# Causal mask of the big attention: from a product on TensorE to an addition on VectorE

### Which function is being tuned?

```python
q = (query @ w_q + b_q).reshape(B_, T_, NUM_HEADS, HEAD_SIZE)
k = (query @ w_k + b_k).reshape(B_, T_, NUM_HEADS, HEAD_SIZE)
v = (query @ w_v + b_v).reshape(B_, T_, NUM_HEADS, HEAD_SIZE)
logits = jnp.einsum('bthd,bThd->bhtT', q, k) * jax.lax.rsqrt(jnp.float32(HEAD_SIZE))
...
logits = logits - 10000000000.0 * (1.0 - mask)
weights = jax.nn.softmax(logits, axis=-1)
attn = jnp.einsum('bhtT,bThd->bthd', weights, v).reshape(B_, T_, NUM_HEADS * HEAD_SIZE)
out = attn @ w_o + b_o
```

### What does the change do?

The mask products go. The query's scale is negated, so the scores in PSUM are negated scores. VectorE adds a mask of +1e30 above the diagonal block's diagonal (zero elsewhere) to them and takes the row minimum in one operation, which also writes the masked scores to SBUF; that minimum is the negated row maximum. A short memset stands ahead of the operation. ScalarE's exponential reads the masked scores from SBUF, with a scale of -1. GpSimd makes the mask tile once at the start of the stage, and VectorE waits for it before its first work of the stage.

```diff
-    scale = float(1.0 / np.sqrt(np.float32(DH0)))
+    scale = -float(1.0 / np.sqrt(np.float32(DH0)))
...
+        late = c.sb("big_late", [P, T], ctx=ctx)
+        filled_mark = c.sb("big_filled_mark", [P, 2, NT], ctx=ctx)
+        masked = c.sb("big_masked", [P, 2, T], ctx=ctx)
...
                 nc.tensor.matmul(c.bank[:, bank, 0:width], qT[:, slot, i * P:width], kT[:, slot, 0:width],
-                                 start=True, stop=False)
-                nc.tensor.matmul(c.bank[:, bank, i * P:width], c.ident_bf[:, :], c.causal[:, :],
-                                 start=False, stop=True).then_inc(s_filled.sem, 1)
+                                 start=True, stop=True).then_inc(s_filled.sem, 1)
...
-                nc.scalar.activation(probs[:, i, 0:width], c.bank[:, S0 + i % 2, 0:width], ACT.Exp,
-                                     bias=neg_max[:, slot, i:i + 1],
+                nc.scalar.activation(probs[:, i, 0:width], masked[:, i % 2, 0:width], ACT.Exp,
+                                     bias=neg_max[:, slot, i:i + 1], scale=-1.0,
                                      accum_out=total[:, slot, i:i + 1]).then_inc(exp_done.sem, 1)
...
                 dve.wait_ge(s_filled.sem, s_filled.at(u, i + 1))
-                nc.vector.tensor_reduce(neg_max[:, slot, i:i + 1], c.bank[:, S0 + i % 2, 0:(i + 1) * P],
-                                        axis=AX.X, op=ALU.max, negate=True).then_inc(max_ready.sem, 1)
+                width = (i + 1) * P
+                nc.vector.memset(filled_mark[:, slot, i:i + 1], 0.0)
+                nc.vector.tensor_tensor_reduce(masked[:, i % 2, 0:width], c.bank[:, S0 + i % 2, 0:width], late[:, T - width:T],
+                                               1.0, 3e38, ALU.add, ALU.min, neg_max[:, slot, i:i + 1]).then_inc(max_ready.sem, 1)
...
+            dve.wait_ge(late_ready.sem, late_ready.at(0, 1))
             norm.moments(dve, 0)
...
             pool.sem_inc(head_added.sem, 2)
+            nc.gpsimd.memset(late[:, :], 0.0).then_inc(late_filled.sem, 1)
+            pool.wait_ge(late_filled.sem, late_filled.at(0, 1))
+            nc.gpsimd.affine_select(out=late[:, T - P:T], in_=late[:, T - P:T], compare_op=ALU.is_ge, fill=-MASKED,
+                                    base=0, pattern=[[-1, P]], channel_multiplier=1).then_inc(late_ready.sem, 1)
             norm.pool(pool, 0)
```

More of the change, by code:

```diff
@@ L450, in build_big_attention @@
     wo_loaded = [c.counter(f"big_wo_loaded{p}", 16) for p in range(2)]
+    late_filled = c.counter("big_late_filled", 1)
+    late_ready = c.counter("big_late_ready", 1)
     bo_loaded = c.counter("big_bo_loaded", 16)
@@ L754, in build_big_attention @@
     y_added.end(B)
-    bo_loaded.end(1)
+    for s in (bo_loaded, late_filled, late_ready):
+        s.end(1)
     for s in (*w_loaded, *wo_loaded):
```

### Where does the old version spend its time?

The page is one execution under the profiler, slowest core; times in us unless marked ns, Lnnn a source line. Parts: engine busy times, 40 slices in busy tenths (PEclk is TensorE's granted clock), DMA queues, the critical chain, the costliest instruction groups (busy, mean ns, idle before and its releaser), DMA issues. The chain is left out here.

```text
span 3863.4 us, 59724 instructions
## 1 busy us (share of the span) xinstructions
PE 3546.8 (92%) x23540; PEld 2152.1 (56%) x23540; DVE 1805.0 (47%) x5895; ACT 1094.6 (28%) x2238; POOL 270.1 (7%) x323
## 2 busy tenths in 40 slices
PE   8989899995799999559999998999997998899998
PEld 5656566663466665336666555444444665544444
DVE  4544445445365564446556434333335554333333
ACT  2323233331054454014454442000001444200000
POOL 0000000001011121101101000000000000000000
PEclk9999999997699998569999778999998998999999
DMA  2111111110000000010000001112210001012121
GB/s 68 44 41 44 38 48 43 43 43 8 13 2 2 2 2 2 6 42 1 2 2 2 1 2 57 30 32 44 32 14 13 2 2 53 9 30 45 31 32 31
DMA packets 35522, 92.30 MB, mean 24 GB/s; under 512 B 7012, under 2 KB 12260, under 8 KB 32744
## 3 DMA queue, kind: packets, MB, share of 16 engines
q1 hardware_dynamic: 32232, 80.82, 8.8%
q0 software_dynamic: 3072, 8.39, 0.7%
HBM read 69.93 MB, written 2.10 MB: 19 GB/s over the span
## 5 line engine op out<-in xcount | busy, mean ns | idle before, releaser
L2103 DVE CUSTOM_DVE_ANT_0 splat_added<-bank,splat_mask 128x384 f32<-128x384 f32 (+3 forms) x512 | 230.7, 488 | 203.0 <-PE bank L1799 201.5
L2103 DVE CUSTOM_DVE_ANT_0 differential_added<-bank,differential_mask 128x384 f32<-128x384 f32 (+3 forms) x512 | 231.7, 488 | 154.9 <-PE bank L1799 148.3
L1799 PE MATMUL bank<-splat_k_strip,splat_q_strip 32*128 32x128 f32 (+7 forms) x1024 | 279.5, 499 | 6.3 <-DVE splat_tops L2103 5.7
L1799 PE MATMUL bank<-differential_k_strip,differential_q_strip 32*128 32x512 f32 (+3 forms) x1024 | 263.7, 495 | 12.8 <-DVE differential_q_rows L2103 12.0
L1828 PE MATMUL bank<-differential_top_strip,differential_k_strip 32*128 32x512 f32 (+3 forms) x1024 | 271.6, 490 | 0.0
L1828 PE MATMUL bank<-splat_q_strip,splat_k_strip 16*128 16x512 f32 (+7 forms) x1024 | 271.1, 468 | 0.0
L696 DVE COPY big_pT<-bank 128x128 f32<-128x128 f32 (+3 forms) x256 | 125.7, 491 | 290.1 <-PE bank L546 289.0
L523 PE MATMUL bank<-x_normed_T,big_w 128*128 128x512 f32 x512 | 251.8, 617 | 0.0
L1901 ACT ACTIVATE splat_pT<-bank 128x512 f32<-128x512 f32 (+1 forms) x384 | 188.7, 524 | 212.5 <-PE bank L1828 209.8
L2594 ACT ACTIVATE moe_silu<-bank 128x512 f32<-128x512 f32 x64 | 38.2, 597 | 738.9 <-PE bank L2489 738.9
L1901 ACT ACTIVATE differential_pT<-bank 128x512 f32<-128x512 f32 (+1 forms) x384 | 185.6, 525 | 190.3 <-PE bank L1828 189.3
(11 more groups left out here) (377 smaller groups left out, 6861.8 us busy)
## 6 DMA issues: line engine op xcount, KB each, us to landing
big_w<-in_big_w SPq DMA_DIRECT2D x64, 449.0 KB, 3.2
moe_w<-in_moe_w SPq DMA_DIRECT2D x16, 1248.0 KB, 5.6
moe_rep<-moe_softT SPq DMA_DIRECT2D x128, 128.0 KB
big_wo<-in_big_wo POOLq DMA_DIRECT2D x64, 128.0 KB, 2.3
moe_sw<-in_moe_shared SPq DMA_DIRECT2D x2, 1088.0 KB, 5.4
x_resid<-in_x SPq DMA_DIRECT2D x1, 2048.0 KB, 8.3
out<-x_resid SPq DMA_DIRECT2D x1, 2048.0 KB, 7.5
splat_pT<-in_splat_pos SPq DMA_DIRECT2D x1, 1024.0 KB, 7.1
```

The lines of the kernel that those rows point to most:

```text
L1799: last = nc.tensor.matmul(bank[:, at:at + (i + 1) * P], queries[rows, i * P:(i + 1) * P], keys[rows, 0:(i + 1) * P], start=True, stop=True)
L2103: last = nc.vector.tensor_tensor_reduce(scratch, bank[:, at:at + width], mask[:, T - width:T], 1.0, -3e38, ALU.add, ALU.max, top)
```

### What were the times without the change?

| | us |
|---|---|
| time, median of 3 runs (lowest, highest) | 3861.7 (3861.38, 3867.76) |
| the profiled execution's own time | 3865.12 |
| its span | 3863.4 |
| TensorE busy with products (share of the span) | 3546.8 (92%) |
| VectorE busy | 1805.0 (47%) |
| ScalarE busy | 1094.6 (28%) |
| mask products of the big attention, 256 of 219 ns | 56.1 |
| row maxima of the big attention, 256 of 488 ns | 120.8 |

### What was expected?

TensorE was taken to bound the big attention; of 0.24 us saved a turn, VectorE's longer work left 0.04 to 0.10 us, 3 to 6 us in all, with 1 us for the mask: 3858 us, range 3849 to 3868 us.

### Did it help?

The kernel needs nearly the same time, 0.41% less.

The change made the kernel faster by 0.4%: 3850.08 us (median of 6 runs, 3845.32 to 3854.92) against 3865.2 us for the kernel before (median of 6 runs, 3861.38 to 3868.47). The ratio is 0.9959, with an interval of 0.9947 to 0.9971, so 15.1 us went.

What follows compares the result with a forecast made beforehand.

Steps and rivals of the forecast that it cites:

- The price of a mask product: Big attention on TensorE: each of four mask products a turn takes about 0.06 us of the path, 0.24 us a turn.
- The price of VectorE's longer work: After a turn's last score product: marker and accumulator read add 0.14 us, perhaps 0.2 us, to TensorE's path, less 0.06 us.
- The wait that it rested on: TensorE's transposes waiting for VectorE's normalised row tile 2: 3.7 us lost in 240 us, some 0.2 us a turn.
- TensorE as the bound: Big attention stage: TensorE holds it, with almost no idle time.
- The delay by V's bank: Slower case: longer VectorE chain delays V's bank release and row tile 1's transposes; 0.15 us a turn, 10 us, 3872 us.
- Making the mask on GpSimd: Ahead of the first row statistics: making the new mask costs 1 us once, a guess with no row behind it.
- the prediction's upper bound of 15 us for the mask products: Big attention on TensorE: removing the mask products saves 0.24 us in each of 64 turns, 15 us at most.

### Why was the prediction right in its range and wrong in its size?

**The main cause.** TensorE holds the big attention, and the four mask products of a turn cost it more than their own columns. With the mask products taken away alone, all else as before (the diagonal blocks then go unmasked), a turn took 12.40 us instead of 12.76 and the kernel 3848.98 us, against 3867.74 us for the kernel before beside it; with the whole change it was also 12.40 us, and 3850.08 us. With the mask products put back beside VectorE's fused operation it was 12.76 us again, and 3868.0 us. In a full turn the gain is TensorE's alone.

**The price of a mask product was the step that failed first.** Each float32 product stands in the trace as two passes, each a weight load and a product. The prediction took the price from the start of the mask product to the start of the next one, 0.06 us, four times 0.24 us a turn. In the trace of before, the instruction starts show a second part: a load of float32 weights takes 0.11 us before the next load can start, and with 128 bf16 columns in front of it only 0.06 us of that is covered. So the product behind runs late in its second pass: its start-to-start step was 0.27 us where the products after it had 0.22 us. That is the 1.95 us against 1.89 us for the same eight products. Three of the four mask products cost 0.11 us each; the fourth, ahead of transposes, cost 0.06 us; together 0.39 us. Halving the columns of the mask products left the turn at 12.76 us and the step from load to load at 0.11 us. That rules out a price by columns, and the loads fit it.

**The price of VectorE's longer work was the second step that failed.** The prediction added the records of the marker and the accumulator read, 0.14 us, to the wait of the transposes for the normalised rows and took back 0.14 to 0.20 us of the gain. The durations were right, and the sum was not: records on VectorE overlap. From the start of the maximum to the start of the normalising it was 0.79 us before, 0.80 us after, and 0.80 us with the mask products taken away alone. From the start of the score product, so with the marker ahead of the operation counted in, it was 1.91, 1.87 and 1.86 us: beside the kernel that only lost its mask products the change added 0.01 us, and it is shorter than before, as no mask product stands in between. The last turn of a batch, which has no projections of a next head, is where VectorE's work shows: 11.47 us after against 11.40 us with the mask products taken away alone, four times in the kernel. There TensorE waited 0.96 us for copied transposes and 1.13 us for normalised rows, against 0.91 and 1.11 us.

**The wait that it rested on was read from the wrong place.** The prediction spread the 3.7 us that TensorE lost to the normalised rows in 240 us over the turns, as 0.2 us each. The stretch holds a change of batch. In the kernel before, the transposes' products from 300 to 440 us, all in full turns, have no idle time with a releaser, those from 440 to 475 us, at the end of a batch, have 2.4 us, and those from 475 to 500 us, at the start of the next, the other 1.3 us. The first two of these:

```profile
L546 PE MATMUL bank<-ident,big_probs x110: 272/273/280, 299.8 to 437.4; 128*128 128x128 f32 x110
its engine sat idle before it (us, times) until:
who waited for it (us, times):
```

```profile
L546 PE MATMUL bank<-ident,big_probs x14: 272/272/329, 440.2 to 451.1; 128*128 128x128 f32 x14
its engine sat idle before it (us, times) until:
  DVE big_probs L692: 2.4, 2
```

In a full turn nothing waited there: before, the normalising of row tile 2 ended at 411.34 us and the weight load of its transposes started at 411.50 us, behind the output product. The change narrowed this room from 0.16 to 0.08 us (404.27 and 404.35 us) and did not use it up.

**What held.** TensorE as the bound held: from 260 to 490 us it was busy with products for 219.51 of 230 us after the change. The delay by V's bank, which the prediction named as part of the way to a slower kernel, did turn up, but at 0.04 us a turn, and from TensorE coming earlier, not from VectorE being later: the kernel without mask products and with VectorE's old work shows the same step of 0.47 us in place of 0.43 us in that projection. It leaves 0.39 - 0.04 = 0.35 us a turn, where 0.36 us was measured. Making the mask on GpSimd was put at 1 us as a guess: the first normalised rows start at 13.78 us, against 12.96, 13.06 and 13.23 us in the three kernels without that mask (the one before, and those with the mask products taken away or halved), so it cost 0.55 to 0.82 us.

**Where the sum went.** There are 13 full turns in each of 4 batches: 52 x 0.36 = 19 us, and the shorter last turns (11.47 us instead of 11.71) give 1 us more. The stage gained 15.7 us. About 4 us were given back around the changes of batch: from the last-but-one head's output product of a batch to the first one of the next. For these three stretches, first of before, then of after, the rows give the window, its length, the busy time of TensorE's products and of its weight loads, of VectorE, ScalarE and GpSimd, then the granted clock, the DMA share and GB/s:

```profile
224.60:269.60 45.00, 36.74 (x147) 21.95 (x145) 17.28 (x53) 12.39 (x27) 2.17 (x3) 0.89 0.09 26
447.10:491.80 44.70, 36.44 (x147) 21.83 (x145) 17.29 (x53) 12.39 (x27) 2.17 (x3) 0.89 0.08 26
669.40:713.80 44.40, 36.14 (x146) 21.67 (x145) 17.28 (x53) 12.39 (x27) 2.17 (x3) 0.92 0.09 27
```

```profile
219.90:266.50 46.60, 38.35 (x138) 23.02 (x137) 17.26 (x69) 12.67 (x27) 2.17 (x3) 0.85 0.08 25
439.10:483.90 44.80, 36.40 (x138) 21.63 (x137) 17.28 (x69) 12.67 (x27) 2.17 (x3) 0.89 0.09 26
656.50:703.10 46.60, 38.48 (x138) 23.15 (x137) 17.26 (x69) 12.67 (x27) 2.17 (x3) 0.85 0.09 25
```

They take 138.0 us together instead of 134.1 us, at a granted clock of 0.85, 0.89 and 0.85 instead of 0.89, 0.89 and 0.92. With the mask products taken away alone they take 46.5, 44.7 and 46.5 us at 0.85, 0.89 and 0.85, so VectorE's new work isn't needed for it. With the mask products put back beside the fused operation one of the three was long too: 44.9, 44.6 and 47.1 us at 0.89, 0.89 and 0.86.
**The net, and what was luck.** 3858 us was forecast as likeliest and 3850.08 us measured, inside the range of 3849 to 3868 us, but near its edge; an effect of 4 us was expected and one of 15 us came. The prediction held the kernel likeliest within 0.2%, with a chance of 0.27 for what happened. That the time lay inside the range is in part luck: the forecast was counted from 3861.7 us, the median of three runs, and with three more runs the kernel before stood at 3865.2 us. From 3861.7 us, 15.1 us less would have been 3846.6 us, below the range. That the prediction's upper bound of 15 us for the mask products meets the 15.1 us is chance as well: it was 64 turns of 0.24 us, and the trace has 52 full turns of 0.36 us and 1 us more, less what the changes of batch took.

### What carries over to other kernels?

A short product between wide ones cost TensorE here about twice its own columns (0.11 us against 0.06); the rest fits the weight load behind it, which it is too short to cover. Read the price from the same products with and without it in front of them, over the whole group, not from one start to the next. Records of small operations on VectorE did not add up to a delay here; what counts is from the start of the operation to the start of the one that TensorE waits for. And an idle time in a stretch is to be laid to the turns only when a stretch of full turns alone shows it too.

### What did the runs show of the hardware?

Halving the mask products from 128 to 64 columns saved nothing where the next weights were still being loaded: the product behind started 0.03 us earlier, the pass after that no earlier, and a turn took 12.76 us either way. The Trainium skill, in "TensorE: Matmul & The Clock Gate", section "Back-to-back issue gap", says that the step of pairs of load and product is set by both; the trace agrees, with 0.11 us for a mask product whose own columns take 0.06 us.

The marker and the accumulator read around the fused operation of VectorE added 0.01 us to the chain, from the score product to the normalising, although their records have 0.14 us. The Trainium skill, in "VectorE: DVE Perf Modes", section "The DRAIN you can't avoid", says that the next operation waits until the pipe is empty, and that one that isn't held back starts earlier. The trace shows the earlier start: the accumulator read and the reciprocal at 403.66 us, with the fused operation's record ending at 403.73 us.

The exponential from SBUF was slower than from PSUM, 722 against 687 ns for 512 columns; in the full turn with the mask products put back, still 12.76 us, this cost nothing.
